# Sharing out the rectified k differences, the first image's Q and K, and a scalar chain in an eight-core attention kernel

**Profile.** How to read it: one execution, slowest core, us unless ns; L and a number is a source line. 1 busy time by engine, 2 the same in 40 slices (tenths; PEclk the granted TensorE clock), 3 DMA queues, 4 the chain that set the end, 5 groups by cost and what they waited for, 6 DMA issues and landing times. The chain is left out here.

```text
span 913.8 us, 19720 instructions; the slowest of 8 cores (904.5 to 913.8 us)
## 1 busy us (share of the span) xinstructions
PE 854.0 (93%) x7481; PEld 541.0 (59%) x7481; DVE 693.5 (76%) x1483; ACT 513.9 (56%) x669; POOL 453.1 (50%) x613
## 2 busy tenths in 40 slices
PE   4999999999979999999999999999998899999996
PEld 4999999788833333333333333333333677787775
DVE  4777665789997899999999999999994554344323
ACT  3544444788712677788878877777774222322221
POOL 4348322467757455576787765555421433223223
PEclk9999999999989999999999999999999799999998
DMA  7755552397642343233321222212101000000000
GB/s 190 223 177 194 180 174 70 129 325 292 268 162 84 106 133 104 103 128 133 134 70 60 77 82 82 83 49 74 48 7 48 0 1 1 1 1 1 24 1 24
DMA packets 26509, 92.41 MB, mean 101 GB/s; under 512 B 3632, under 2 KB 5808, under 8 KB 26288
## 3 DMA queue, kind: packets, MB, share of 16 engines
q1 hardware_dynamic: 26416, 91.14, 29.8%
HBM read 59.68 MB, written 27.26 MB: 95 GB/s over the span
## 5 line engine op out<-in xcount | busy, mean ns | idle before, releaser
L1124 DVE TENSOR_REDUCE neg_max<-pS 128x2 f32<-128x512 f32 x512 | 333.9, 683 | 20.4 <-PE pS L934 6.2
L1068 ACT ACTIVATE probs<-pST,exp_scale 128x1024 f32<-128x1024 f32 x256 | 279.6, 1118 | 103.8 <-PE pST L961 103.5
L995 PE MATMUL pO<-probs,V 128*32 128x256 f32 x2048 | 163.2, 391 | 1.1 <-ACT ot L1075 1.1
L1357 POOL TENSOR_TENSOR prod_lo<-raw,prod_hi 128x512 fp32r<-128x512 f32 x36 | 46.2, 1282 | 128.6 <-ACT prod_hi L1428 128.6
L934 PE MATMUL pS<-K 128*128 128x256 bf16 x508 | 98.8, 276 | 9.8 <-DVE neg_max L1124 6.5
L913 PE MATMUL pS<-K,Q 32*128 32x256 bf16 x516 | 100.6, 272 | 7.9 <-DVE neg_max L1124 2.0
L961 PE MATMUL pST<-qT,K 32*128 32x256 bf16 x1024 | 100.1, 272 | 0.0
L913 PEld LDWEIGHTS pS<-K,Q 32*128 32x128 bf16 x516 | 30.1, 92 | 106.2 <-DVE neg_max L1124 64.9
L1765 DVE TENSOR_TENSOR K<-K,pC 128x512 f32<-128x512 f32 x32 | 22.0, 687 | 89.4 <-PE pC L1540 89.3
L1444 ACT ACTIVATE K<-pG 128x512 f32<-128x512 f32 x36 | 21.5, 598 | 116.3 <-PE pG L1527 116.3
L275 POOL TENSOR_TENSOR gray_lo<-gray,gray_hi 128x516 fp32r<-128x516 f32 x32 | 41.7, 1303 | 82.2 <-ACT gray_hi L314 82.2
(11 more groups left out here) (290 smaller groups left out, 1926.8 us busy)
## 6 DMA issues: line engine op xcount, KB each, us to landing
xin<-x SPq DMA_DIRECT2D x32, 768.0 KB, 4.3
raw<-qkv_scratch SPq DMA_DIRECT2D x32, 768.0 KB, 4.5
qkv_scratch<-qk SPq DMA_DIRECT2D x16, 1024.0 KB, 5.0
qkv_scratch<-vt SPq DMA_DIRECT2D x16, 512.0 KB, 3.4
K<-Q SPq DMA_DIRECT2D x64, 64.0 KB, 2.0
gate_raw<-gate_t SPq DMA_DIRECT2D x4, 576.0 KB, 5.4
up_raw<-up_t SPq DMA_DIRECT2D x4, 576.0 KB, 5.6
down_raw<-down_t SPq DMA_DIRECT2D x4, 576.0 KB, 5.5
```

Source lines behind the costliest of these rows:

```text
L995: last = nc.tensor.matmul(pO[32 * j:32 * j + 32, g % 2, :], V[r][:, kt, 8 * (g // 2) + 2 * j + g % 2, :], pr_[g % 2][:, j, kt, :], start=( ...
L1068: nc.scalar.activation(pr_[g % 2][:, 2 * h2:2 * h2 + 2, :, :], pST[h2][:, :, :, :], ACT.Exp, scale=esc[:, 0:1]).then_inc(s_exp, 1)
L1124: nc.vector.tensor_reduce(nm[n % 2][:, :, h], pS[c % 2][:, :, :], AXX, ALU.max, negate=True).then_inc(s_red, 1)
L1357: nc.gpsimd.tensor_tensor(pl[q % 3][:, :], prod[q % 2][:, :], ph[q % 3][:, :].bitcast(F32), ALU.subtract).then_inc(s_plo, 1)
```

**Starting point.**

| what | value |
|---|---|
| time, median of 3 runs (lowest to highest) | 915.2 us (914.32 to 915.66) |
| profiled execution: time, span of the core shown | 915.53 us, 913.8 us |
| span: busy PE, DVE, ACT, POOL | 854.0, 693.5, 513.9, 453.1 us |
| projections, 175 to 252 us: busy PE, DVE, ACT, POOL | 77.0, 73.9, 60.3, 55.5 us |
| one chunk in steady state, start to start: VectorE | 5.92 us (215.10 to 221.02) |
| one chunk in steady state, start to start: TensorE | 5.57 us (215.47 to 221.04) |
| granted TensorE clock, 252 to 262, 262 to 272, 272 to 278, 278 to 290 us | 0.83, 0.92, 0.56, 1.00 |
| first S matmul, first neg_max behind it | 278.92, 279.35 us |

**Computes.**

```python
def fake_quant(x):                        # one scale for the whole tensor
    mn, mx = jnp.minimum(jnp.min(x), 0.0), jnp.maximum(jnp.max(x), 0.0)
    scale = jnp.maximum((mx - mn) / 255, 1e-08)
    zp = jnp.round(-mn / scale)
    return (jnp.clip(jnp.round(x / scale) + zp, 0.0, 255) - zp) * scale

h = edges(x)                                            # (32, 256, 256)
qkv = fake_quant_rows(h) @ fake_quant_columns(qkv_w).T + qkv_b
q, k, v = qkv.reshape(B, N, 3, H, D).transpose(2, 0, 3, 1, 4)
attn = softmax(einsum("bhnd,bhmd->bhnm", fake_quant(q), fake_quant(k)) / 4)
out = einsum("bhnm,bhmd->bhnd", attn, fake_quant(v))
h = layernorm(h + fake_quant(out) @ fake_quant(proj_w).T + proj_b)
h = layernorm(h + mixture_of_experts(h))
```

**Modification.** The k differences are rectified by ScalarE (Relu, behind the third Q/K row of the next chunk) instead of GpSimd; the q differences stay where they are. For image 0, VectorE rounds Q before it rounds K; of Q, ScalarE writes the even groups and GpSimd the odd ones, of K, VectorE writes the even groups and GpSimd the odd ones, and the first four S matmuls wait for the even halves alone. In the scalar chain, the maximum and the reciprocal that make `rest` are put between the first links and are no longer waited for one by one.

```diff
 def quant_scalars(...)
+    nc.vector.tensor_scalar(rest, mx, 1e-30, None, ALU.max)
     link(nc.vector.tensor_tensor(tmp, mx, nmn, ALU.add))
+    nc.vector.reciprocal(rest, rest)
     link(nc.vector.tensor_scalar(scale, tmp, 1.0 / QMAX, 1e-8, ALU.mult, ALU.max))
...
-    link(nc.vector.tensor_scalar(rest, mx, 1e-30, None, ALU.max))
-    link(nc.vector.reciprocal(rest, rest))
     link(nc.vector.scalar_tensor_tensor(tmp, tmp, QMAX + 0.4999, rest, ALU.add, ALU.mult))
...
 projections, ScalarE
+                        def rectified(n):
+                            o = over[n % 2][:, 1, :, :]
+                            act.wait_ge(s_dif, 2 * n + 2)
+                            nc.scalar.activation(o, o, ACT.Relu).then_inc(s_over1, 1)
...
                                 if m < 2 and n + 2 < NCH:
                                     rounded(n + 2, m)
+                                if m == 2 and n > 0:
+                                    rectified(n - 1)
                                 if m == 2 and n + 2 < NCH:
                                     integers(n + 2)
+                        rectified(NCH - 1)
 projections, VectorE, scores(n, q)
-                            dve.wait_ge(s_over, 2 * n + q + 1)
+                            dve.wait_ge(s_over1 if q else s_over, n + 1)
 projections, GpSimd, excess(n, q)
-                            pool.wait_ge(s_dif, 2 * n + q + 1)
-                            nc.gpsimd.tensor_scalar(o, o, BIG, 0.0, ALU.min, ALU.max).then_inc(s_over, 1)
+                            if q == 0:
+                                pool.wait_ge(s_dif, 2 * n + 1)
+                                nc.gpsimd.tensor_scalar(o, o, BIG, 0.0, ALU.min, ALU.max).then_inc(s_over, 1)
...
 attention, GpSimd
-                    rounds(0, (0,))
                     pool.wait_ge(s_rnd, 1)
-                    q_ints(0)
+                    nc.gpsimd.tensor_scalar(Q[0][:, 1::2, :], raw[0][:, 0:2, :], own1[:, 1:2], ownm[:, 1:2], ALU.mult, ALU.add).then_inc(s_qq, 2)
+                    pool.wait_ge(s_kr, 1)
+                    nc.gpsimd.tensor_scalar(K[0][:, 1::2, :], raw[0][:, 2:4, :], own1[:, 1:2], kone[:, 1:2], ALU.mult, ALU.add).then_inc(s_kr, 1)
...
 attention, TensorE, S_room(n, c) at c == 0, and behind it
                             if n == 0:
                                 pe.wait_ge(s_k0, 2)
                             else:
                                 pe.wait_ge(s_ki, 2 * n)
-                            pe.wait_ge(s_qq, 2 * n + 2)
+                                pe.wait_ge(s_qq, 2 * n + 2)
+                        if n == 0 and c == J:
+                            pe.wait_ge(s_qq, 2)
+                            pe.wait_ge(s_kr, 2)
...
 attention, ScalarE
-                    act.wait_ge(s_kr, 1)
-                    nc.scalar.activation(K[0][:, 1::2, :], raw[0][:, 2:4, :], ACT.Identity, bias=kone[:, 1:2],
-                                         scale=own1[:, 1:2]).then_inc(s_k0, 1)
+                    act.wait_ge(s_rnd, 1)
+                    nc.scalar.activation(Q[0][:, 0::2, :], raw[0][:, 0:2, :], ACT.Identity, bias=ownm[:, 0:1],
+                                         scale=own1[:, 0:1]).then_inc(s_k0, 1)
 attention, VectorE
                     dve.wait_ge(s_ld[0], 16)
+                    nc.vector.tensor_scalar(raw[0][:, 0:2, :], raw[0][:, 0:2, :], qinv[:, 0:1], MAGIC, ALU.mult, ALU.add).then_inc(s_rnd, 1)
                     nc.vector.tensor_scalar(raw[0][:, 2:4, :], raw[0][:, 2:4, :], qinv[:, 1:2], MAGIC, ALU.mult, ALU.add).then_inc(s_kr, 1)
```

More of the change, by code:

```diff
@@ L502, in build @@
                 s_vt = sem("vt_ready")
-                s_mm, s_mmv = sem("qk_minmax"), sem("v_minmax")
+                s_mm, s_over1 = sem("qk_minmax"), sem("k_pair_excess_ready")
                 w_parts = [(k, wT[:, k, :], slice(0, 4 * P)) for k in range(KC)]
@@ L624, in least_value @@
                             dve.wait_ge(s_vt, 2 * n + 2)
-                            nc.vector.tensor_reduce(nmn[:, 4, n:n + 1], vt[n % 2][:, :, :], AXY, ALU.min, negate=True).then_inc(s_mmv, 1)
+                            nc.vector.tensor_reduce(nmn[:, 4, n:n + 1], vt[n % 2][:, :, :], AXY, ALU.min, negate=True)
                         def scores(n, q):
@@ L767, in room @@
                             sp.wait_ge(s_k0, 2)
+                            sp.wait_ge(s_kr, 2)
                         else:
@@ L778, in place @@
                         sp.wait_ge(s_qq, 2 * n + 2)
+                        if n == 0:
+                            sp.wait_ge(s_k0, 2)
                         if n >= 2:
```

**Predicted.** VectorE was taken to bound the projections, 5.9 us a chunk against TensorE's 5.57. From 915.2 us, 5.5 (projections), 1.3 (hand-over) and 0.3 (scalar chain) were subtracted, giving 908.1 us, range 904.8 to 911.8.

**Effect.** The kernel now needs 0.68% less time.

| | before | after |
|---|---|---|
| time, median (lowest to highest) | 914.97 us (914.32 to 915.66) | 908.69 us (907.41 to 910.17) |
| ratio, 95% interval | | 0.9932 (0.9915 to 0.9949) |
| profiled execution: time, span of the slowest core | 915.53, 913.8 us | 908.39, 906.7 us |

The account below looks back on a forecast made before the run.

Parts of the forecast that it names:

- VectorE gains 0.40 us a chunk: Projections: without the rectifier beside it, VectorE's later pair operation falls from 1.08 to 0.68 us, its chunk to 5.52 us.
- TensorE becomes the pace: Projections: TensorE's 5.57 us a chunk sets the pace, saving 0.35 us a chunk over some 13 steady chunks, 4.5 us.
- The Relu is free on ScalarE: Projections: ScalarE pays 0.6 us a chunk for the Relu, where it idles 0.98 us waiting for TensorE.
- What was feared: Projections: ScalarE stands at the Relu for GpSimd's difference, 0.5 us a chunk, 8 us over 16; near 923 us; slower 0.05.
- The projections end 5.5 us earlier: End of the projections: 4.5 us from the steady chunks and about 1 us from the last ones, where VectorE works alone.
- The hand-over from the projections to the attention brings 1.3 us through the clock: Before the attention: less TensorE idle time may keep the clock up and end the 18 constant matmuls sooner; 1.3 us counted.
- The scalar chain before the experts brings 0.3 us: Before the experts: the chain gives about 0.3 us.

**Why the prediction was right, and which term was mis-sized.**

The forecast was 908.1 us in a range of 904.8 to 911.8; the kernel takes 908.69 us, from 914.97, ratio 0.9932 (0.9915 to 0.9949). The main cause of the gain is that one of two GpSimd rectifiers per chunk no longer runs beside VectorE. With a rectifier of the same size put back on GpSimd, on data that nobody waits for, and the Relu still on ScalarE, the kernel took 914.41 us, ratio to the kernel before 0.9995 (0.9979 to 1.0012).

- **VectorE gains 0.40 us a chunk: right.** VectorE's second operation on a pair was to fall from 1.08 to 0.68 us where the rectifier goes. It did, at the q pair alone, and the chunk fell from 5.90 to 5.50 us, where 5.52 had been forecast. The rows after the change show how the two engines get in each other's way. The remaining rectifier starts at 246.21 us, while VectorE's first operation on the pair runs until 246.68, and takes 0.94 us where it takes 0.62 alone. The second operation starts at 246.61, while the rectifier runs until 247.15, and takes 0.40 us more than alone. GpSimd's difference, which starts ahead of the first operation (244.83), keeps its 1.29 us, and the first operation, which starts within its last 0.22 us, takes 0.10 us more. So it is the one that starts later that gets longer, each time by some 0.12 to 0.15 us less than the overlap: one stands for the other for most of the overlap, and there is no common slow-down. The Trainium skill, "SBUF — State Buffer", section "SBUF: two separate sides", says that a port pair shared by VectorE and GpSimd is held by the one that starts first for its whole instruction, for VectorE operations with two SBUF inputs against GpSimd operations that read SBUF; the trace agrees as to who stands, with 0.32 us of 0.47 and 0.40 of 0.54 stood out. That it is the ports was not tested apart.
- **TensorE becomes the pace: in part.** TensorE's chunks came every 5.57 us before too; VectorE, at 5.9 us, fell behind beside it, and what it had lost was paid at the end, between TensorE's last projection and the first transpose of the extremes. That time fell from 15.94 to 9.87 us in the median. At 5.50 against 5.57 us a chunk neither engine now leads by much: VectorE waits for TensorE's V five times or more on every core, three times at most before.
- **The Relu is free on ScalarE: right but for one chunk.** It takes 0.63 us and starts 0.57 us behind the move ahead of it, where ScalarE had stood 0.98 us for TensorE; early in the projections that idle time is 0.46 us now. There is no more table loading than before, five loads in both kernels. The Trainium skill, "ScalarE: Activation LUTs", section "Table sets: the hidden batching unit", puts relu into every table set, and the trace agrees with those five loads. What was feared, ScalarE standing at the Relu because GpSimd's difference follows VectorE, is there (11.8 us in all on the slowest core, 3.2 at most). In most chunks TensorE does not feel it. In the one where VectorE waits for the store of V it does: on seven of the eight cores TensorE stood 1.2 to 3.0 us for ScalarE's moves, and on core 4 its clock fell to 0.50 behind that (208 to 210 us). Through this its projections take 91.56 us in the median, 89.43 before. How much of it VectorE's wait would have cost without the Relu was not measured.
- **The projections end 5.5 us earlier: the mis-sized term.** The transpose behind them comes 3.6 us earlier in the median of the cores (105.35 to 101.79 us): 6.1 us are gained behind the last projection, and 2.1 are lost as TensorE stands within them (medians, which do not add up exactly). Where the waits are short the gain is larger: the core that waited least for the store of V took 103.5 us before (no wait) and 98.9 after (1.7 us), 4.6 us less. Against that, the one wait for the store of V grew from 2.3 to 4.7 us in the median, which the prediction left out. With the loads of images 0 and 1 issued at the end of the projections instead of among the stores, that wait was gone, the stretch took 98.8 us on all cores, and the kernel 905.27 us, ratio 0.9889 (0.9871 to 0.9908). The transfers show why: from 185 to 215 us their engines were busy 0.89 and 0.88 of the time with the loads among the stores (cores 1 and 4), and 0.75 and 0.78 with the loads late (cores 1 and 2). So the loads fill the transfers for a while, a quicker VectorE comes to its store earlier, while that is still under way, and part of its gain is handed back as waiting.
- **The hand-over from the projections to the attention brings 1.3 us through the clock: right in the mechanism, and more than was counted.** It is 1.9 us in the median (7.04 to 5.19, from the transpose to the first S matmul). Six cores have 5.2 us, the 18 constant matmuls taking 4.06 us at a granted clock of 1.00. On two the clock fell, to 0.57 on the slowest core, behind 1.6 us of idle time, and there the stretch is 6.8 and 6.9 us. That sharing out Q and K gains nothing by itself was tested: alone, with the interleaved chain, it took 914.74 us, ratio 0.9999 (0.9979 to 1.0020). That the Relu opens the door to it was tested too: alone it took 909.35 us, ratio 0.9940 (0.9920 to 0.9961), with TensorE at the hand-over standing 1.11 us for GpSimd's Q. By itself the Relu thus brings 5.2 us (against 914.57 for the kernel before, run beside it), of 6.3 for the whole change, and the rest needs both parts together, though the intervals of the two ratios overlap; the stretch at the hand-over, 6.5 against 5.2 us, is the surer measure.
- **The scalar chain before the experts brings 0.3 us: seen in its rows, not in the end.** From the maxima to the inverse it fell on the slowest core from 2.18 to 1.92 us (702.17 to 704.35 before, 695.73 to 697.65 after). The stretch from there to the end is 212.9 us before and 213.3 after, with 1.8 us between the cores of one run, so 0.3 us can't be told.

The sum came out 0.6 us from the time, and that closeness is in part luck. Over the eight cores the median span fell by 5.2 us (909.9 to 904.7), against 7.1 counted: the projections gave 1.9 us less, the hand-over 0.6 us more, and the last 0.3 us is not to be seen. The slowest core, which sets the time, gained more than the median, 6.3 us by the times; which core that is differs between executions.

**What to carry to other kernels.**

An engine that is busy all the time may be slowed by its neighbour, not by its own work: compare the durations of one instruction over its turns (0.68 and 1.08 us for the same shape), and look what another engine does beside the long ones. A gain on the pacing engine moves it to the next limit, so look which wait it already has in the same stretch (here one store, 2.3 us) and ask whether it comes to it earlier. A stage that readies operands behind a fixed run of constant matmuls gains only when that run gets shorter.

**What the runs showed of the hardware beyond that.**

- VectorE's operation on two SBUF tensors of 128x512 f32 took 0.68 us alone, 1.08 beside GpSimd's rectifier, and up to 1.75 beside GpSimd's difference of two tensors, which itself took 1.70 us there instead of 1.30. Of two that overlapped, it was the one that had started later that got longer.
- The granted clock fell to half behind 3.65 us of idle TensorE on all eight cores (with the rectifier put back), and behind 1.6 us on two cores (0 and 6) but not on two others (5 and 7) of the same execution, so that 18 matmuls took 5.7 or 4.06 us.
